# Two attention passes of a graph network: engine loops against groups written out with constant numbers

## The chip, the cores and the metric

The kernel runs on one core of a Trainium2 chip, with all five engines: TensorE (PE in the profile, its weight loads PEld), VectorE (DVE), ScalarE (ACT), GpSimd (POOL) and SyncE (SP), which issues the DMAs. The metric is the device time of one execution in microseconds, the median of several runs.

## The reference, cut to what matters

64 graphs of 128 nodes with 512 features each; eight heads of 64. Everything is float32. The kernel computes

```python
def _attn(q, k, v, mask):                       # per graph and head
    scores = einsum('bhid,bhjd->bhij', qh, kh) * HD ** -0.5
    scores = where(mask[:, None] > 0, scores, -inf)
    return einsum('bhij,bhjd->bhid', softmax(scores), vh)

edge = _ln(_attn(lin(x, n2e_q), lin(x, n2e_k), lin(x, n2e_v), adj^T) + x, norm1)        # pass 1
node = _ln(x + _attn(lin(x, e2n_q), lin(edge, e2n_k), lin(edge, e2n_v), adj), norm2)    # pass 2
out  = _ln(node + lin(gelu(lin(node, ffn_w1)), ffn_w2), norm3)                          # feed-forward
return _layernorm(x + out)
```

## The kernel before, in words

The program is written engine by engine, and every order between engines is a semaphore with a count. Work is tiled into groups of four graphs (512 tokens, `GB` = 4), 16 groups (`NG`) a pass. Two attention passes run one after the other as groups 0 to 15 and 16 to 31, then a feed-forward pass of 16 groups.

To keep float32 accuracy each factor is split into a high and a low part, and each product is three matmuls (high by high, high by low, low by high). One group is four units `u` of two heads. A unit on TensorE is: project the keys and the queries (12 matmuls each, line 877), weigh the values of an earlier unit by its probabilities (line 861), transpose normed tokens (line 843) where they are due, project the values of one graph (line 877), and the score products of the unit (line 928, 12 matmuls, with the low half of the query written at line 755). ScalarE copies the high parts and takes exponentials (line 526), VectorE takes the low parts, masks the scores and takes their maximum (line 766), adds up the weighed values (line 703) and takes statistics (line 708); GpSimd splits values and sources and adds biases. SyncE loads, transposes the probabilities by DMA and stores. TensorE's four projection banks and two score banks are the buffers between it and the others.

Each engine's stream of groups is made by `over_passes` (line 253), which calls `over_groups` (line 104) once for each pass. `over_groups` writes out groups 0 and 1 of the pass with constants, runs six rounds of two groups in a loop of the engine (`Fori`, line 109, the engine's own branch and registers), and writes out the last two. So groups 2 to 13 and 18 to 29 run in loops, and each loop returns to its start five times. Within the loop the group's number is a register value, and each wait's count and each DMA's address is computed from it with register instructions on the engine itself (line 84 and others). Some waits in the loop have a carrier, a small instruction on which the wait on a register hangs: `gate` (line 87) writes one column with a memset on VectorE (line 92), `pool_gate` (line 97) adds one column on GpSimd (line 101). With a constant number both helpers leave the carrier out:

```python
def gate(engine, semaphore, value, scratch):
    if not isinstance(value, int):
        engine.wait_ge(semaphore, value)
        engine.memset(scratch, 0.0)
    else:
        engine.wait_ge(semaphore, value)
```

A group's body asks for its neighbours' passes (`before`, `own`, `after`) because at a pass's edge the next group belongs to the other pass. Group 15 also loads and splits the weights of the second pass. The feed-forward pass calls `over_groups` itself (lines 1098, 1133, 1190, 1301, 1357), with its own loop of six rounds.

Of the kernel before, what the change touches and what calls it, by code (L numbers as in the profile page):

```python
# [32 lines left out]
NG = B // GB  # L33
# [70 lines left out]
def over_groups(engine, body, start=0):  # L104

    body(start, 0)
    body(start + 1, 1)
    with engine.Fori(start // 2 + 1, (start + NG) // 2 - 1) as i:
        body(2 * i, 0)  # L110
        body(2 * i + 1, 1)
    body(start + NG - 2, 0)
    body(start + NG - 1, 1)
# [115 lines left out]
def attention_passes(nc, ctx, m, block, passes, feed_forward, nodes_features, residual, identity_in):  # L229
# [4 lines left out]
    last_group = 2 * NG  # L234
# [15 lines left out]
    def at(group, value):  # L250
        return isinstance(group, int) and group == value

    def over_passes(engine, body):

        for n in range(2):
            def neighbours(group, parity):
                if isinstance(group, int):
                    body(group, parity, (group - 1) // NG, n, (group + 1) // NG)
                else:
                    body(group, parity, n, n, n)  # L260

            over_groups(engine, neighbours, n * NG)
        body(last_group, 0, 1, None, None)

    def sb(n, shape, dtype, where):
# [89 lines left out]
    def weight_in(sp, n, w):  # L355
        sp.dma_start(weight_raw[w][:], passes[n]["w" + w].rearrange("(c p) n -> p c n", p=P)).then_inc(weights_in[w], 16)

    def value_bias_in(sp, n):
        sp.dma_start(bias_v[:], row(passes[n]["bv"])).then_inc(bias_v_in, 16)
# [39 lines left out]
    @block.sync  # L399
    def _(sp):  # L400
        value_weights = passes[0]["wv"].rearrange("(c p) n -> p c n", p=P)
        for c in range(C):
            sp.dma_start(source_raw[:, c, :], source_view[0][:, c, 0:GT]).then_inc(first_source_in[c], 16)
            sp.dma_start(weight_raw["v"][:, c, :], value_weights[:, c, :]).then_inc(first_weight_in[c], 16)
        weight_in(sp, 0, "k")
        weight_in(sp, 0, "q")
        for tile, data in ((identity[:], identity_in), (bias_q[0][:], passes[0]["bq"]), (bias_k[0][:], passes[0]["bk"]),
                           (bias_q[1][:], passes[1]["bq"]), (bias_k[1][:], passes[1]["bk"]),
                           (gain_column[0][:], passes[0]["gain"]), (shift_column[0][:], passes[0]["shift"]),
                           (gain_column[1][:], passes[1]["gain"]), (shift_column[1][:], passes[1]["shift"])):  # L410
            sp.dma_start(tile, data).then_inc(constants_in, 16)
        sp.dma_start(adj[:], passes[0]["adjacency"][:, 0:GB, :]).then_inc(adj_in, 16)
        load_source(sp, 1, 0)
        value_bias_in(sp, 0)
        load_tokens(sp, 0, 0, 0)

        def body(g, parity, before, own, after):
            if ends(g):
                store_turned(sp, g - 2, 1, GB - 1)
                feed_forward.load_bias(sp)  # L420
                turn_probabilities(sp, C * g - 1)
                return
            load_tokens(sp, g, own, 1)
            if not at(g, last_group - 1):
                following = g + 1 - after * NG
                sp.wait_ge(mask_ready, g + 1)
                sp.dma_start(adj[:], passes[after]["adjacency"][:, bass.ds(following * GB, GB), :]).then_inc(adj_in, 16)
            if starts(g):

                sp.wait_ge(weight_lo, 3 * C)  # L430
                for w in "vkq":
                    weight_in(sp, 1, w)
            if own == 1 and after == 1:

                sp.wait_ge(query_ready, C * (g + 1 - NG))
                sp.dma_start(query_raw[:], query_view[:, :, bass.ds((g + 1 - NG) * GT, GT)]).then_inc(query_in, 16)
            if after == 2:

                sp.wait_ge(query_ready, C * NG)
                for n in range(2):  # L440
                    feed_forward.load(sp, n)
            if not starts(g):
                turn_probabilities(sp, C * g - 1)
            if not below(g, 2):
                store_turned(sp, g - 2, own, 3)

            load_tokens(sp, g, own, 2)
            turn_probabilities(sp, C * g)

            load_tokens(sp, g, own, 3)  # L450
            load_source(sp, g + 2, own)
            turn_probabilities(sp, C * g + 1)
            if not starts(g):
                store_turned(sp, g - 1, before, 0)

            if own != after and after == 1:

                sp.wait_ge(weight_lo, 4 * C)
                sp.dma_start(query_raw[:], query_view[:, :, 0:GT]).then_inc(query_in, 16)
                sp.wait_ge(biased, C * NG)  # L460
                value_bias_in(sp, 1)
            if not at(g, last_group - 1):
                load_tokens(sp, g + 1, after, 0)
            if not starts(g):
                store_turned(sp, g - 1, before, 1)
            turn_probabilities(sp, C * g + 2)
            if not starts(g):
                store_turned(sp, g - 1, before, 2)
                if before == 1:
                    store_tokens(sp, g - 1, 1 - parity)  # L470
            if after == 2:
                for n in range(2, 4):
                    feed_forward.load(sp, n)

        over_passes(sp, body)

    def copy_turned(act, g, own, b):
        own = pass_of(g, own)
# [9 lines left out]
    def _(act):  # L488
# [117 lines left out]
                weights_high(1, "q")  # L606
                split_queries(g + 1)

        over_passes(act, body)

    def inverse_spread(pool, g):

# [5 lines left out]
    @block.gpsimd  # L618
    def _(pool):
        nc.gpsimd.memset(half[:], -0.5).then_inc(zeroed, 1)  # L620
        nc.gpsimd.memset(pool_scratch[:], 0.0).then_inc(zeroed, 1)
        pool.wait_ge(zeroed, 6)

        def value_low(g, parity, b):

            pool_gate(pool, proj_split, value_place(g, b) + 1, pool_scratch)
            nc.gpsimd.tensor_copy(v_part[parity][1][:, b, :], v_rest[:, b % 2, :]).then_inc(v_middle_ready, 1)
            pool.wait_ge(v_middle_ready, GB * g + b + 1)
            nc.gpsimd.tensor_tensor(v_part[parity][2][:, b, :], v_rest[:, b % 2, :], v_part[parity][1][:, b, :],  # L629
                                    ALU.subtract).then_inc(values_ready, 1)  # L630

        def split_queries(g):

            for c in range(C):
                pool.wait_ge(query_hi_ready, C * (g - NG) + c + 1)
                nc.gpsimd.tensor_tensor(query_lo[:, c, :], query_raw[:, c, :], query_hi[:, c, :].bitcast(F32),
                                        ALU.subtract).then_inc(query_ready, 1)

        def split_source(g, parity, chunks):
            for c in chunks:  # L640
                pool.wait_ge(source_hi_ready, C * g + C + c + 1)
                nc.gpsimd.tensor_tensor(source_lo[1 - parity][:, c, :], source_raw[:, c, :],  # L642
                                        source_hi[1 - parity][:, c, :].bitcast(F32), ALU.subtract).then_inc(source_ready, 1)

        def add_bias(g, u):
            pool.wait_ge(tokens_in[u], 16 * g + 16)
            nc.gpsimd.tensor_tensor(pair(tokens, u), pair(tokens, u),  # L647
                                    bias_v[:, u * P:(u + 1) * P].rearrange("p (o d) -> p o d", o=1).to_broadcast([P, GB, P]),
                                    ALU.add).then_inc(biased, 1)

        value_low(0, 0, 0)
        pool.wait_ge(bias_v_in, 16)
        add_bias(0, 0)

        def body(g, parity, before, own, after):
            if ends(g):
                return
            value_low(g, parity, 1)
            split_source(g, parity, range(0, 2))
            add_bias(g, 1)  # L660

            value_low(g, parity, 2)
            split_source(g, parity, range(2, 4))
            add_bias(g, 2)

            if not starts(g):
                inverse_spread(pool, g - 1)
            value_low(g, parity, 3)
            if own == 1 and after == 1:
                split_queries(g + 1)  # L670
            add_bias(g, 3)
            if not at(g, last_group - 1):
                value_low(g + 1, 1 - parity, 0)
                if own != after:
                    pool.wait_ge(bias_v_in, 16 * after + 16)
                add_bias(g + 1, 0)

        over_passes(pool, body)

    def centre(dve, g, parity):  # L680
        dve.wait_ge(rstd_ready, g + 1)
# [33 lines left out]
    def _(dve):  # L715
# [117 lines left out]
                weights_low(1, "q")  # L833
                first_queries()

        over_passes(dve, body)

    def turn(pe, g, parity, b):

# [25 lines left out]
    def _(pe):  # L865
# [95 lines left out]
                scores(g, u, 0)  # L961
                scores(g, u, 1)

        over_passes(pe, body)

    final = last_group - 1

# [460 lines left out]
```

## Time and profile before

| what | value |
|---|---|
| time, median of 3 runs | 2949.8 us (2947.25 to 2950.87) |
| the profiled execution | 2950.69 us, its span 2948.9 us |
| TensorE busy (PE) | 2864.6 us, 97% of the span |
| weight loads (PEld) | 2393.6 us, 81% |
| VectorE busy | 1761.7 us, 60% |
| ScalarE busy | 1551.1 us, 53% |
| GpSimd busy | 1118.1 us, 38% |
| bytes moved by DMA | 295.43 MB, mean 100 GB/s |

The profile is of one execution. The span runs from the first to the last instruction. The attention passes fill it up to about 1520 us, the feed-forward the rest; VectorE and ScalarE are far busier in the first part than in the second, so their shares of the whole say little about either. Instructions that a sequencer handles alone (register, branch, semaphore) are marked with a q (DVEq, ACTq, PEldq) and are not counted as busy.

### The profile page before, as it was taken

The page shows a single profiled execution, that of the slowest core. Times are in us where ns is not written, and L with a number is a line of the kernel's source. Part 1 is how long each engine was busy: PE and PEld are TensorE (multiplying, and loading weights), DVE is VectorE, ACT ScalarE, POOL GpSimd, SP SyncE. Part 2 cuts the span into 40 slices and gives each one's busy share as a digit, 9 for nine tenths or more (in the row PEclk, how much of TensorE's full clock was granted, in tenths as well). Part 3 has the DMA queues.
Part 4 walks back from the last instruction along what each step waited for, and adds up shares of the span by engine and source line. Part 5 has one row for each costly group of instructions (what it writes and reads, how often), then busy time and mean ns, then how long its engine had stood idle before and what let it go on. Part 6 is the DMA issues. An engine that isn't in the chain of part 4 may idle for free.

```text
span 2948.9 us, 54948 instructions
## 1 busy us (share of the span) xinstructions
PE 2864.6 (97%) x17920; PEld 2393.6 (81%) x17920; DVE 1761.7 (60%) x5972; ACT 1551.1 (53%) x4138; POOL 1118.1 (38%) x1115
## 2 busy tenths in 40 slices
PE   9999999999899999999979999999999999999997
PEld 7888877888788888888868888888888888888886
DVE  7888888888888888888873333322333332233333
ACT  6777777777787787787864222222222222222221
POOL 3443534344355645546522322333312333321233
PEclk9999999999999999999999999999999999999998
DMA  7554444444566766756664101011101011110101
GB/s 198 125 115 120 118 111 118 114 125 109 149 151 157 180 162 157 175 147 168 162 170 134 57 29 53 33 57 57 57 30 55 33 52 57 57 57 28 58 14 57
DMA packets 487992, 295.43 MB, mean 100 GB/s; under 512 B 278912, under 2 KB 410112, under 8 KB 487808
## 3 DMA queue, kind: packets, MB, share of 16 engines
q1 hardware_dynamic: 487808, 293.49, 37.5%
q14 instruction: 131, 1.07, 0.1%
q8 instruction: 53, 0.87, 0.1%
HBM read 159.21 MB, written 67.11 MB: 77 GB/s over the span
## 4 chain that ended last, share of the span: by engine, by line
PE 80%; DVE 8%; issue 5%; ACT 4%; POOL 1%; DMA 0%; DVEq 0%; SPq 0%; ACTq 0%; POOLq 0%
PE proj L1326 23%; PE proj L877 23%; PE score L1340 12%; PE proj L1340 12%; PE score L928 4%; PE att_out L861 4%; ACT att_probs L526 2%; DVE normed L703 2%; PE att_turn L843 2%; ACT turned L483 1%; DVE att_p_lo L775 1%; DVE att_q_lo L755 1%; DVE att_stats L708 1%; DVE att_k_lo L750 1%; ACT att_p_hi L533 0%
## 5 line engine op out<-in xcount | busy, mean ns | idle before, releaser
L1259 DVE TENSOR_TENSOR hidden_lo<-hidden,hidden_hi 128x512 fp32r<-128x512 f32 x256 | 188.2, 735 | 935.0 <-ACT hidden_hi L1111 935.0
L1118 ACT ACTIVATE hidden<-proj,ffn_bias 128x512 f32<-128x512 f32 x256 | 176.8, 691 | 996.3 <-PE proj L1326 996.3
L526 ACT ACTIVATE att_probs<-att_probs,att_minus_max 128x128 f32<-128x128 f32 x1024 | 397.7, 391 | 169.8 <-DVE att_minus_max L766 169.8
L775 DVE TENSOR_TENSOR att_p_lo<-att_probs,att_p_hi 128x512 f16<-128x512 f32 x256 | 232.5, 947 | 150.1 <-ACT att_p_hi L533 150.1
L101 POOL TENSOR_TENSOR pool_scratch<-pool_scratch 128x1 f32<-128x1 f32 x144 | 38.1, 264 | 698.5 <-DVE ffn_moments L1199 396.4
L1178 POOL TENSOR_TENSOR source_lo<-source_raw,source_hi 128x512 fp32r<-128x512 f32 x60 | 79.3, 1322 | 449.6 <-ACT source_hi L1129 449.6
L766 DVE CUSTOM_DVE_ANT_0 att_probs<-score,att_mask 128x128 f32<-128x128 f32 x1024 | 226.7, 287 | 18.8 <-PE score L928 9.7
L877 PE MATMUL proj<-weight_v_hi,source_hi 128*128 128x512 f32 x512 | 216.1, 422 | 9.9 <-DVE weight_v_lo L724 7.2
L483 ACT ACTIVATE turned<-att_turn,att_shift,att_gain 128x128 f32<-128x128 f32 x512 | 193.0, 458 | 59.2 <-PE att_turn L843 59.2
L642 POOL TENSOR_TENSOR source_lo<-source_raw,source_hi 128x512 fp32r<-128x512 f32 x128 | 163.0, 1296 | 126.7 <-ACT source_hi L549 126.7
L877 PE MATMUL proj<-source_hi,weight_k_hi 128*128 128x512 f32 x512 | 201.0, 393 | 2.3 <-DVE weight_k_lo L724 2.3
L877 PE MATMUL proj<-weight_v_hi,source_lo 128*128 128x512 f32 x512 | 202.4, 395 | 0.0
L877 PE MATMUL proj<-weight_v_lo,source_hi 128*128 128x512 f32 x512 | 201.2, 393 | 0.0
L877 PE MATMUL proj<-source_lo,weight_k_hi 128*128 128x512 f32 x512 | 200.7, 392 | 0.0
L877 PE MATMUL proj<-source_hi,weight_k_lo 128*128 128x512 f32 x512 | 199.3, 389 | 0.0
L1326 PE MATMUL proj<-source_hi,w_lo 128*128 128x512 f32 x512 | 199.2, 389 | 0.0
L1326 PE MATMUL proj<-source_hi,w_hi 128*128 128x512 f32 x512 | 199.2, 389 | 0.0
L1326 PE MATMUL proj<-source_lo,w_hi 128*128 128x512 f32 x512 | 199.2, 389 | 0.0
L526 ACT ACTIVATION_READ_ACCUMULATOR att_probs<-att_probs,att_minus_max 128x1 f32 x1024 | 193.0, 188 | 0.0
L861 PEld LDWEIGHTS att_out<-att_v,att_pt_hi 128*128 128x128 f16 x3072 | 149.2, 98 | 44.5 <-issue 44.5
L647 POOL TENSOR_TENSOR att_tokens<-att_tokens,bias_row 128x512 f32<-128x512 f32 x128 | 181.4, 1417 | 1.0 <-DMA att_tokens<-in_x 1.0
L861 PE MATMUL att_out<-att_v,att_pt_hi 128*128 128x64 bf16 x3072 | 163.9, 193 | 9.1 <-POOL att_v L629 9.1
(149 smaller groups left out, 8358.9 us busy)
## 6 DMA issues: line engine op xcount, KB each, us to landing
att_tokens<-in_x SPq DMA_DIRECT2D x128, 256.0 KB, 3.0
edges_t<-turned SPq DMA_DIRECT2D x64, 256.0 KB, 2.5
source_raw<-edges_t SPq DMA_DIRECT2D x16, 1024.0 KB, 6.1
att_query_raw<-in_x_t SPq DMA_DIRECT2D x16, 1024.0 KB, 6.8
nodes_t<-turned SPq DMA_DIRECT2D x64, 256.0 KB, 2.8
source_raw<-nodes_t SPq DMA_DIRECT2D x16, 1024.0 KB, 6.1
normed<-nodes SPq DMA_DIRECT2D x16, 1024.0 KB, 5.6
ffn_weight_raw<-in_x SPq DMA_DIRECT2D x16, 1024.0 KB, 8.1
```

Source lines behind the costliest of these rows:

```text
L483: last = nc.scalar.activation(turned[:, b % 2, c, :], turn_bank[:, c * P:(c + 1) * P], ACT.Identity, bias=shift_column[own][:, c:c + 1], s ...
L526: nc.scalar.activation(probs[:, j, :], probs[:, j, :], ACT.Exp, bias=minus_max[:, j:j + 1], scale=-1.0, accum_out=row_sum[:, side, j:j + 1 ...
L642: nc.gpsimd.tensor_tensor(source_lo[1 - parity][:, c, :], source_raw[:, c, :], source_hi[1 - parity][:, c, :].bitcast(F32), ALU.subtract). ...
L647: nc.gpsimd.tensor_tensor(pair(tokens, u), pair(tokens, u), bias_v[:, u * P:(u + 1) * P].rearrange("p (o d) -> p o d", o=1).to_broadcast([ ...
L766: nc.vector.tensor_tensor_reduce(out=probs[:, 4 * h + j, :], in0=score_bank[h][:, j * P:(j + 1) * P], in1=mask[:, 2 * h + j // 2, :], scal ...
L775: nc.vector.tensor_tensor(p_lo[:, 4 * h:4 * h + 4, :], probs[:, 4 * h:4 * h + 4, :], p_hi[:, 4 * h:4 * h + 4, :], ALU.subtract).then_inc(p ...
L861: last = nc.tensor.matmul(out, p, value, start=(i == 0), stop=(i == len(products) - 1))
L877: last = nc.tensor.matmul(bank[:], stationary, moving, start=(c == 0 and i == 0), stop=(c == C - 1 and i == 2))
L1118: nc.scalar.activation(hidden[:, c % 2, :], up_bank[c % 2][:], ACT.Gelu, bias=bias_1[:, c:c + 1]).then_inc(activated, 1)
L1259: nc.vector.tensor_tensor(hidden_lo[:, c % 2, :], hidden[:, c % 2, :], hidden_hi[:, c % 2, :].bitcast(F32), ALU.subtract).then_inc(hidden_ ...
L1326: last = nc.tensor.matmul(up_bank[c % 2][:], w, s, start=(i == 0), stop=(i == len(products) - 1))
L1340: last = nc.tensor.matmul(down_bank[b][:], h, w, start=(c == 0 and i == 0), stop=(c == FC - 1 and i == 2))
```

## The change

`over_passes` no longer calls `over_groups`. It writes all 32 groups out with constant numbers, on every engine, in the same order as before; the closing call with `last_group` stays. Since every group's number is now a constant, no wait in the two passes is on a register, no address there is computed by a register, and `gate` and `pool_gate` leave their carriers out in all groups. The neighbours' passes come from the group's number, as they did in the groups written out before. The feed-forward pass keeps its loop.

```diff
-    def over_passes(engine, body):
-
-        for n in range(2):
-            def neighbours(group, parity):
-                if isinstance(group, int):
-                    body(group, parity, (group - 1) // NG, n, (group + 1) // NG)
-                else:
-                    body(group, parity, n, n, n)
-
-            over_groups(engine, neighbours, n * NG)
+    def over_passes(body):
+
+        for group in range(last_group):
+            body(group, group % 2, (group - 1) // NG, group // NG, (group + 1) // NG)
         body(last_group, 0, 1, None, None)
...
-        over_passes(sp, body)
+        over_passes(body)
...
-        over_passes(act, body)
+        over_passes(body)
...
-        over_passes(pool, body)
+        over_passes(body)
...
-        over_passes(dve, body)
+        over_passes(body)
...
-        over_passes(pe, body)
+        over_passes(body)
```

## Rows read from the trace of the kernel before

**Rows 1.** The page: span, busy time of TensorE, chain by engine.
```profile
span 2948.9 us, 54948 instructions
...
PE 2864.6 (97%) x17920; PEld 2393.6 (81%) x17920; DVE 1761.7 (60%) x5972; ACT 1551.1 (53%) x4138; POOL 1118.1 (38%) x1115
...
PE 80%; DVE 8%; issue 5%; ACT 4%; POOL 1%; DMA 0%; DVEq 0%; SPq 0%; ACTq 0%; POOLq 0%
```

**Rows 2.** Timeline of TensorE where group 5 ends: start us, us, instruction.
```profile
289.42 0.28 PE L928 MATMUL score<-att_k_hi,att_q_lo 128*128 128x256 f32 x1
289.54 0.40 PE L877 MATMUL proj<-source_hi,weight_k_hi 128*128 128x512 f32 x1
```

**Rows 3.** Work by stretch: bounds, length, then as the first line names.
```profile
core 0: us, PE busy (x) PEld busy (x) DVE busy (x) ACT busy (x) POOL busy (x), PEclk, DMA share, GB/s
102.43:671.36 568.93, 548.41 (x4419) 462.65 (x4417) 490.12 (x1932) 419.20 (x1296) 246.89 (x276) 1.00 0.48 117
865.48:1425.42 559.94, 547.76 (x4418) 462.58 (x4417) 475.26 (x1932) 443.06 (x1344) 306.47 (x324) 1.00 0.66 164
671.36:717.14 45.78, 45.48 (x371) 38.59 (x369) 40.44 (x154) 35.00 (x108) 19.41 (x18) 1.00 0.51 122
819.70:865.48 45.78, 45.48 (x370) 38.59 (x369) 39.10 (x153) 37.05 (x113) 24.78 (x23) 1.00 0.62 144
1425.42:1471.20 45.78, 45.48 (x370) 38.58 (x369) 39.02 (x152) 37.01 (x112) 24.94 (x24) 1.00 0.67 163
243.43:289.42 45.99, 45.61 (x371) 38.60 (x369) 40.68 (x162) 34.99 (x108) 20.40 (x23) 1.00 0.49 120
289.42:338.94 49.52, 45.87 (x370) 38.48 (x369) 41.15 (x162) 34.85 (x108) 20.73 (x23) 1.00 0.46 112
...
1050.87:1098.70 47.83, 45.89 (x371) 38.51 (x370) 39.59 (x165) 36.90 (x113) 24.88 (x28) 1.00 0.66 162
717.14:819.70 102.56, 94.56 (x738) 79.58 (x737) 87.21 (x318) 80.34 (x236) 38.20 (x36) 0.97 0.52 130
```

**Rows 4.** The loop's line L109, 287 to 295 us: count, min/median/max ns, first and last start.
```profile
L109 ACTq COMPARE_BRANCH  x1: 45/45/45, 288.4 to 288.4; - x1
L109 ACTq FUSED_REGOPS  x1: 78/78/78, 288.6 to 288.6; - x1
...
L109 DVEq COMPARE_BRANCH  x1: 68/68/68, 289.3 to 289.3; - x1
L109 DVEq FUSED_REGOPS  x1: 85/85/85, 292.9 to 292.9; - x1
```

**Rows 5.** The same line, 1048 to 1055 us, ScalarE's instructions.
```profile
L109 ACTq COMPARE_BRANCH  x1: 45/45/45, 1049.8 to 1049.8; - x1
...
L109 ACTq FUSED_REGOPS  x1: 78/78/78, 1053.3 to 1053.3; - x1
```

**Rows 6.** Waits, 102.43 to 671.36 us: total us, times, longest.
```profile
DVE att_dve_scratch L92 <- issue: 15.1, 5, 3.1
...
PE score L928 <- DVE att_q_lo L755: 11.3, 5, 2.4
```

**Rows 7.** Timeline of VectorE where the first loop has ended.
```profile
671.18 0.87 DVE L708 BATCH_NORM_STATS2 att_stats<-normed 128x6 f32<-128x128 f32 x4
671.97 0.28 DVE L766 CUSTOM_DVE_ANT_0 att_probs<-score,att_mask 128x128 f32<-128x128 f32 x1
```

**Rows 8.** The carriers' lines L92 and L101 in the attention passes (100 to 1440 us).
```profile
L92 DVE MEMSET att_dve_scratch<- x288: 59/59/59, 102.8 to 1414.6; 128x1 f32 x144
...
L101 POOL TENSOR_TENSOR pool_scratch<-pool_scratch x120: 185/195/651, 105.7 to 1427.5; 128x1 f32<-128x1 f32 x120
```

**Rows 9.** The page: queues of instruction transfers (packets, MB, share of 16 engines).
```profile
q14 instruction: 131, 1.07, 0.1%
q8 instruction: 53, 0.87, 0.1%
```

**Rows 10.** Work by stretch (columns as in Rows 3): one round of the feed-forward's loop.
```profile
1878.75:2052.83 174.08, 174.08 (x770) 144.14 (x769) 54.55 (x112) 46.16 (x72) 48.46 (x44) 1.00 0.14 48
```

## The prediction

> **What bounds the kernel now.** I read the head of the page first, to know which engine sets the time. TensorE is busy 97% of the 2948.9 us span, and 80% of the chain of work that ended last is its own; 8% is VectorE's and 5% "issue", time in which the engine in the chain waited for nothing that the profile shows [rows 1]. So whatever the change gains must come out of the small rest in which TensorE is late, and the question is which of that rest belongs to the loops.
>
> To find it I cut the two attention passes into groups of four graphs. A group's matmuls end with its last score product, and the next group's key projection follows at once [rows 2]. The table of work by stretch, cut there, holds the same work in every line (370 or 371 matmuls a group) and its first number after the bounds is the time it took [rows 3]. Three groups run outside the loops with nothing special in them (14, 17 and 30, at 671.36, 819.70 and 1425.42): each takes 45.78 us, 45.48 of it with TensorE busy. In the loop of the first pass, a group in the middle of a round (5, at 243.43) takes 45.99 us, and the group into which the loop returns (6, at 289.42) takes 49.52 us. In the loop of the second pass the group after a return (22, at 1050.87) takes 47.83 us. The granted clock is 1.00 in all of these lines, so the clock is no part of the difference.
>
> Then I looked at what happens at a return. The rows of the loop's own line, L109, show VectorE's branch at 289.3 us and its next instruction, a register instruction of the same line, at 292.9 us: some 3.5 us in which its sequencer delivers nothing, though the branch itself lasts 68 ns [rows 4]. ScalarE's branch at 288.4 is followed at 288.6. In the second pass ScalarE's sequencer pauses too, from 1049.8 to 1053.3 [rows 5]. The waits of the first loop show how this reaches TensorE: five waits of VectorE for "issue", 15.1 us in all, one per return, and five of TensorE's score products for the query's low half from VectorE, 11.3 us in all [rows 6]. VectorE has little slack (40.68 us busy of 45.99 in the loop), so a pause of 3 us on it is passed on. Where the first loop ends and code goes straight on, VectorE's last statistics of group 13 (671.18) are followed by the mask of the next unit at 671.97, the same place in the program without the pause [rows 7].
>
> **The loops.** Each pass has 16 groups: two written out, six rounds of two in the loop, two written out. The diff writes all out with constants. Nothing is added to the data path: same matmuls, copies, transfers and waits. What goes is, per pass, five returns, the register instructions and the carriers. What it is worth I take as a difference of stretches: the loop of the first pass holds 12 groups (2 to 13) in 568.93 us; written out they should take 12 x 45.78 = 549.36 us, so 19.57 us go. The second loop (18 to 29) takes 559.94 us, so 10.58 us go [rows 3]. Together 30.15 us. As a check from single groups: five returns of 49.52 - 45.78 = 3.74 and seven groups of at most 0.21 (group 5) make 18.7 to 20.2 us in the first pass; five of 47.83 - 45.78 = 2.05 make 10.3 us in the second and leave 0.3 for its seven others. Both fit the stretches, which I use.
>
> **Register instructions and carriers.** In the loops a wait on a register needs an instruction to hang on. On VectorE that is a memset of one column, 59 ns, 144 of them in the two passes or six a group, so 0.35 us a group; on GpSimd a one-column add of 195 ns in the median [rows 8]. Neither counts by itself: written-out groups have none of the first, and their VectorE is busy 40.44 us against 40.68 us for the group in the loop [rows 3], yet both are under TensorE's 45.78 us. GpSimd is busy at most 25 us of a group in these rows. So beyond the returns the sum gives them only the 0.21 us at most that groups in the middle of a round lose, and this is inside the 30.15 us already. If VectorE were the bound, they would be worth up to 24 x 0.35 = 8.4 us; that is the far end on the good side, and it isn't reached, because TensorE already stands at 45.48 busy of 45.78.
>
> **What is late next.** With the pauses gone TensorE runs against itself. What stays are stretches outside the loops: groups 15 and 16, where the weights of the second pass are split, take 102.56 us instead of 91.56 [rows 3]. The change leaves their code as it is; VectorE and ScalarE arrive there from two written-out groups before and after alike. I take 0, with 3.7 us (one return) to either side, since the trace shows no other passage from one written-out run into that stretch.
>
> **The sum.** The profiled execution took 2950.69 us, span 2948.9 and 1.8 around it. 2950.69 - 30.15 = 2920.5. The median of the runs, 2949.8, lies 0.9 lower: 2919.6 us, 1.0% less.
>
> **Rival 1: the stall belongs to the group pair, not to the return** (no change). The price of a return is then the branch alone: TensorE's waits stay where they are, and a round gives back its 68 ns branch and some register instructions, at most the 0.2 us of a middle group: 12 rounds x 0.2 = 2.4 us, 2947.4 us. For it speaks only that the returns come every second group, as the buffers' parity does. Against it: group 14 follows group 13 across the same parity with no return, and takes 45.78 [rows 3, 7]. The Trainium skill points to this rival: "Advanced Engine Details and Errata", section Control Flow Timing, gives a compare-and-branch about 108 ns. By that figure ten returns would be worth an estimated 1.1 us and the kernel would take about 2948.7 us; the row of the branch itself (68 ns) agrees with the size, the 3.5 us behind it do not. Chance 3%.
>
> **Rival 2: code that is never repeated arrives late** (slower). A loop runs from instructions that are already there (ScalarE's return in 0.2 us); 20 of the 24 groups would now have to be brought in fresh, the other four being first rounds, which were new before too. The place is any engine's sequencer in the middle of a group, the price what an uncovered arrival costs, the 3.5 us of [rows 4]. It decides at 30.15 / 20 = 1.5 us a group; one uncovered arrival a group makes 20 x 3.5 - 30.15 = 40 us more than before, 2990 us. Against it: the written-out groups are fresh code and run at 45.78, and the transfers of instructions take 0.1% of the DMA engines' time on either queue, 1.94 MB together [rows 9], so several times that is still nothing. For it: no stretch longer than four groups has been seen. Chance 5%.
>
> **Rival 3: VectorE cannot hold the pace over sixteen groups** (a smaller gain). It is busy 39.1 to 40.7 of 45.78, and waits besides for others. If a deficit builds up that two or four written-out groups hide, TensorE loses time as it does in the loop. I price it at half a microsecond a group, 24 x 0.5 = 12: 2931.6 us. Against: the groups in the middle of a round, which start with VectorE 3 us behind, catch up at 45.99. Chance 6%.
>
> **Rival 4: the third loop falls out of place** (a smaller gain). The feed-forward keeps its loop, but its code now starts elsewhere. That such a place matters the trace shows: ScalarE's return is quick in the first pass and takes 3.5 us in the second with almost the same body [rows 4, 5]. If a return there begins to stall, five returns at no more than the 3.9 us that one costs in the first pass (19.57 / 5) make up to 19.6 us: 2939.2. Against: in a round of the feed-forward TensorE is busy all of 174.08 us, and VectorE 54.55 us [rows 10], so most of a pause there would be covered. Chance 6%.
>
> **How the numbers follow.** Forecast 2919.6 us at 80%, its own range 2914 to 2926 (3.7 us for the transition and about 2 us for the spread of the runs to either side). To hold the time 8 times in 10 the range takes in most of Rival 3: 2913 to 2932. Faster by over 0.2% (under 2943.9; about what a measurement of this kernel can tell from no change): 80 + 6 + 6 = 92%, less 1% for a mixture that eats the gain: 0.91. Within 0.2%: 0.04. Slower: 0.05.
>
> **What would show it.** Right: every group from 2 to 13 and 18 to 29 at 45.8 us, no branch row of L109 before the feed-forward, no wait of VectorE for "issue" at a group's end, no wait of TensorE's scores for the query's low half. Wrong: written-out groups above 46.5 us, "issue" waits of any engine spread over the groups (Rival 2), waits for VectorE growing from group to group (Rival 3), a feed-forward round above 174.1 us (Rival 4), or steps of 49.5 us every second group (Rival 1).

## The result, and the profile after

The changed kernel takes 2920.17 us (median of 4 runs, 2919.7 to 2921.71) against 2949.8 us before: a ratio of 0.990, 95% interval 0.9888 to 0.9913. Forecast were 2919.6 us, 2913 to 2932. The profiled execution took 2920.29 us, its span 2918.5, which is 30.4 less than before.

The page after, the lines that answer to [rows 1] and [rows 9]:

```profile
span 2918.5 us, 50564 instructions
...
PE 2862.3 (98%) x17920; PEld 2396.2 (82%) x17920; DVE 1744.8 (60%) x5684; ACT 1551.6 (53%) x4138; POOL 1094.2 (37%) x995
...
q8 instruction: 111, 1.82, 0.2%
q14 instruction: 94, 0.77, 0.1%
...
PE 94%; ACT 2%; DVE 2%; issue 1%; DMA 0%; SPq 0%; POOLq 0%; POOL 0%; DVEq 0%; ACTq 0%
```

TensorE now makes 94% of the chain, 80% before, and "issue" fell from 5% to 1%. The transfers of instructions are worth a look: one queue (q8) moves twice as much as before. It is TensorE's, as the runs below show: it stays at 53 packets wherever TensorE keeps its loops of two groups. The other queue (q14) moves less, 94 packets against 131, although the other engines' code is longer now; with VectorE alone back in its loops it moves 130. A loop whose code has to be brought in again for each round moves more than the same groups written out.

Work by stretch of the kernel after (columns as in [rows 3]), in the order: groups 2 to 13, groups 18 to 29, group 14, groups 15 and 16, groups 6 and 22, which followed a return before, and a round of the feed-forward:

```profile
103.03:652.39 549.36, 545.81 (x4418) 463.03 (x4417) 481.25 (x1792) 419.98 (x1296) 232.72 (x216) 1.00 0.52 122
846.03:1395.38 549.35, 545.80 (x4418) 463.01 (x4417) 468.57 (x1790) 443.60 (x1344) 297.15 (x265) 1.00 0.69 168
652.39:698.17 45.78, 45.48 (x370) 38.58 (x369) 40.09 (x150) 35.00 (x108) 19.40 (x18) 1.00 0.52 122
698.17:800.26 102.09, 94.69 (x739) 79.08 (x737) 87.97 (x317) 80.08 (x236) 38.00 (x36) 0.97 0.52 131
...
286.15:331.93 45.78, 45.48 (x370) 38.59 (x369) 40.09 (x150) 35.00 (x108) 19.39 (x18) 1.00 0.52 119
1029.15:1074.92 45.77, 45.47 (x370) 38.58 (x369) 39.01 (x151) 36.96 (x112) 24.76 (x23) 1.00 0.70 168
1848.34:2022.42 174.08, 174.08 (x770) 144.19 (x768) 54.55 (x112) 46.15 (x72) 48.45 (x44) 1.00 0.14 48
```

Every group that ran in a loop takes what the written-out groups took before: 549.36 and 549.35 us for twelve, against 568.93 and 559.94. The two stretches give 30.16 us of the 30.4; the rest is mainly 0.5 us less in groups 15 and 16, 0.2 less in group 31 and 0.6 more at the start. VectorE's timeline at the end of group 5, the place of [rows 2] and [rows 4], has no gap:

```profile
285.21 0.87 DVE L702 BATCH_NORM_STATS2 att_stats<-normed 128x6 f32<-128x128 f32 x4
286.00 0.27 DVE L760 CUSTOM_DVE_ANT_0 att_probs<-score,att_mask 128x128 f32<-128x128 f32 x1
```

### The profile page after: what moved, and what is told of

It reads as the page before. It is cut to its first block, busy times and chain, and to the rows that moved or that the text cites. A ratio compares the mean times of both kernels' runs of the same rounds, so it can differ in the third digit from the quotient of the medians.

```text
span 2918.5 us, 50564 instructions
## 1 busy us (share of the span) xinstructions
PE 2862.3 (98%) x17920; PEld 2396.2 (82%) x17920; DVE 1744.8 (60%) x5684; ACT 1551.6 (53%) x4138; POOL 1094.2 (37%) x995
## 4 chain that ended last, share of the span: by engine, by line
PE 94%; ACT 2%; DVE 2%; issue 1%; DMA 0%; SPq 0%; POOLq 0%; POOL 0%; DVEq 0%; ACTq 0%
PE proj L871 34%; PE proj L1320 24%; PE score L1334 12%; PE proj L1334 12%; PE score L922 6%; PE att_out L855 5%; PE att_turn L837 2%; ACT turned L477 1%; ACT att_probs L520 0%; DMA ffn_weight_raw<-in_w 0%; DVE normed L697 0%; DVE ffn_stats L1217 0%; DMA att_weight_v_raw<-in_n2e_v_w 0%; DVE att_p_lo L769 0%; DVE att_stats L702 0%
## 5 line engine op out<-in xcount | busy, mean ns | idle before, releaser
L769 DVE TENSOR_TENSOR att_p_lo<-att_probs,att_p_hi 128x512 f16<-128x512 f32 x256 | 212.3, 868 | 150.7 <-ACT att_p_hi L527 150.7
L621 POOL CAST att_v<-att_v_rest 128x512 bf16<-128x512 f32 x128 | 95.6, 747 | 400.6 <-DVE att_v_rest L736 400.6
```

The source lines that it names most:

```text
L769: nc.vector.tensor_tensor(p_lo[:, 4 * h:4 * h + 4, :], probs[:, 4 * h:4 * h + 4, :], p_hi[:, 4 * h:4 * h + 4, :], ALU.subtract).then_inc(p ...
```

## The experiments

The theory: an engine's sequencer pauses at a loop's return, because the code it returns to has to be brought in again, and TensorE waits for that engine. The rivals: the step belongs to the pair of groups; registers and carriers are the price; TensorE's own loop is. Streams of different engines are independent, so each engine can be given its loop or not by itself. All kernels with loops in the passes use this, made from the changed kernel:

```diff
-    def over_passes(body):
+    def over_passes(body, engine=None):
 
-        for group in range(last_group):
-            body(group, group % 2, (group - 1) // NG, group // NG, (group + 1) // NG)
+        if engine is None:
+            for group in range(last_group):
+                body(group, group % 2, (group - 1) // NG, group // NG, (group + 1) // NG)
+        else:
+            for n in range(2):
+                def neighbours(group, parity):
+                    if isinstance(group, int):
+                        body(group, parity, (group - 1) // NG, n, (group + 1) // NG)
+                    else:
+                        body(group, parity, n, n, n)
+
+                over_groups(engine, neighbours, n * NG)
         body(last_group, 0, 1, None, None)
```

The fences of stretches below have the columns of [rows 3]; the first line of each is groups 2 to 13, the second groups 18 to 29, if nothing else is said. 549.36 us is the time of twelve groups without any loss.

**VectorE alone written out.** `over_passes(body, sp)`, `(body, act)`, `(body, pool)` and `(body, pe)`; VectorE calls `over_passes(body)`.

> Only VectorE's stream is written out in both attention passes; SyncE, ScalarE, GpSimd and TensorE keep their loops with their registers. Theory A (the pause of VectorE's sequencer at the loop's return is the cost, ScalarE's pause adds in the second pass): in the first pass the group after a return falls from 49.5 us to 46.0 or less and the stretch of groups 2 to 13 from 568.9 to 549.4 to 552; in the second pass ScalarE still pauses about 3.5 us at each return, so that its stretch stays between 549.4 and 559.9; in all 2920 to 2932 us. Rival B (the step of every second group belongs to the pair of groups, or to TensorE's own loop): the steps of 49.5 us stay, 2946 to 2950 us.

Measured: 2925.53 us, ratio to before 0.9915 (0.9898 to 0.9932).

```profile
102.47:652.71 550.24, 545.70 (x4419) 462.93 (x4418) 485.86 (x1791) 419.65 (x1296) 243.77 (x276) 1.00 0.51 121
846.80:1402.53 555.73, 547.43 (x4418) 462.75 (x4417) 468.84 (x1790) 442.98 (x1344) 306.34 (x324) 1.00 0.65 165
```

ScalarE's rows of the loop's line at a return of the second pass (count, min/median/max ns, first and last start):

```profile
L109 ACTq COMPARE_BRANCH  x1: 45/45/45, 1030.3 to 1030.3; - x1
L109 ACTq FUSED_REGOPS  x1: 78/78/78, 1032.8 to 1032.8; - x1
```

One engine's loop, undone, takes 18.7 of the 19.6 us out of the first pass, with TensorE still in its loop. In the second pass ScalarE still pauses, 2.5 us here, and 6.4 us stay. The step belongs neither to the pair of groups nor to TensorE's loop. Written out, VectorE loses its memsets along with its returns; the runs on the carriers below put both kinds together at 3.5 us in these twelve groups, so by far the most of the 18.7 us belongs to the returns.

**VectorE and ScalarE written out.** As above, with ScalarE's call without its engine too.

> VectorE and ScalarE written out; SyncE, GpSimd and TensorE keep their loops. Theory A: no pausing engine is left in a loop; what is left is the 0.05 to 0.21 us that TensorE's register instructions cost a group, 24 groups, so 2920.5 to 2925 us, both stretches 549.4 to 552 us. Rival B: 2946 to 2950 us. Rival C (register instructions and the loops of the other engines carry a good part of the gain): 2930 us or more.

Measured: 2919.32 us, 0.9899 (0.9882 to 0.9915).

```profile
102.08:651.44 549.36, 545.81 (x4419) 462.99 (x4418) 485.03 (x1791) 419.66 (x1296) 244.50 (x276) 1.00 0.51 121
843.48:1392.84 549.36, 545.82 (x4418) 462.99 (x4417) 470.61 (x1791) 443.54 (x1344) 308.46 (x324) 1.00 0.65 167
```

The whole gain, with SyncE, GpSimd and TensorE in loops, on registers, and GpSimd's carriers in place. TensorE's loop and registers cost nothing to the hundredth of a microsecond, where 0.05 to 0.21 us a group had been expected.

**VectorE alone in the loop.** Only VectorE calls `over_passes(body, dve)`.

> The reverse: all engines written out, VectorE alone keeps its loops with its registers and carriers. Theory A: first pass as before less what the other engines' registers cost, 566 to 569 us for groups 2 to 13; second pass with VectorE's pause alone, 552 to 560 us; in all 2939 to 2950 us. Rival B with TensorE's loop as the cause: 2920 to 2923 us.

Measured: 2941.71 us, 0.9973 (0.9963 to 0.9983).

```profile
102.67:666.85 564.18, 550.33 (x4419) 465.25 (x4418) 484.55 (x1932) 418.48 (x1296) 233.92 (x216) 0.99 0.50 119
858.88:1415.06 556.18, 547.90 (x4419) 462.59 (x4417) 474.33 (x1932) 442.49 (x1344) 293.40 (x265) 1.00 0.69 166
```

The waits that name it (engine and line that waits, whom for: us, times, longest), over the span:

```profile
DVE att_dve_scratch L92 <- issue: 33.7, 10, 4.7
...
PE score L932 <- DVE att_q_lo L759: 14.5, 11, 3.0
```

And the group after the second return of the first pass (group 6):

```profile
287.25:337.62 50.37, 47.05 (x371) 39.81 (x369) 41.32 (x165) 34.85 (x108) 19.35 (x18) 0.97 0.46 109
```

Ten waits for "issue", five returns in each pass, 3.4 us each on average. With them 14.8 us are lost in the first pass, a little less than expected, and 6.8 in the second. Not all of the 14.8 us is waiting: in this group and in group 8 the granted clock fell to 0.50 (1.2 of 2.4 GHz) for 3.4 us each, with 6.2 us of TensorE's work in the two places together, so that an estimated 3 us are slower matmuls behind the pauses. The second pass, with its clock at 1.00, shows that pauses of two engines don't simply add: VectorE's alone 6.8, ScalarE's alone 6.4, both 10.6.

**The carriers put back.** In `gate` and `pool_gate` of the changed kernel the test on the value goes:

```diff
-    if not isinstance(value, int):
-        engine.wait_ge(semaphore, value)
-        engine.memset(scratch, 0.0)
-    else:
-        engine.wait_ge(semaphore, value)
+    engine.wait_ge(semaphore, value)
+    engine.memset(scratch, 0.0)
...
-    if not isinstance(value, int):
+    if True:
         engine.tensor_tensor(scratch[:, 0:1], scratch[:, 1:2], scratch[:, 2:3], ALU.add)
```

> The changed kernel with the carriers put back in all groups: the memset behind each of gate's waits on VectorE and the one-column add behind each of pool_gate's waits on GpSimd, now on constants (also in the feed-forward's groups outside its loop). Theory A: they lie beside TensorE, 2919.5 to 2922 us. Rival D (VectorE is so near the bound that its carriers count, six of 59 ns in each of 32 groups): up to 11 us more, 2931 us.

Measured: 2928.79 us, 0.9929 (0.9912 to 0.9945): 8.6 us more than the changed kernel. The theory's part on the carriers falls.

```profile
104.19:657.01 552.82, 547.38 (x4419) 462.70 (x4418) 489.18 (x1933) 419.20 (x1296) 243.72 (x276) 1.00 0.51 121
853.03:1402.39 549.36, 545.81 (x4418) 463.03 (x4417) 475.40 (x1935) 443.59 (x1344) 308.17 (x325) 1.00 0.69 168
```

And the wait that came with them, over the span (engine and line that waits, whom for: us, times, longest):

```profile
PEld att_out L852 <- POOL att_v L620: 11.4, 22, 1.2
```

The second pass has no loss at all, the first 3.5 us in twelve groups; the rest of this execution's 7.5 us lies mainly in groups 14 to 17 (2.4) and ahead of group 2 (1.2). In the changed kernel the wait shown here is 0.3 us, once. It names GpSimd's parts of the values, which GpSimd makes from the rest that VectorE writes: a chain of both engines. Which of the two carriers counts was asked next.

**One kind of carrier at a time.** The two parts of the diff above, each alone.

> The changed kernel with only gate's memsets on VectorE put back in all groups; GpSimd has no adds. The run with both carriers took 8.6 us more than the changed kernel and had its groups of the first pass at 46.07 us. Theory D1 (VectorE's 0.35 us a group is what counts, since VectorE hands the value's rest to GpSimd late): 2924 to 2929 us, groups of the first pass above 45.9 us. Rival D2 (GpSimd's adds count): 2919 to 2922 us.

> The changed kernel with only pool_gate's one-column adds on GpSimd put back in all groups. Theory D1: 2919 to 2922 us, groups at 45.78. Rival D2: 2924 to 2929 us.

Measured: with VectorE's memsets 2920.63 us, 0.9902 (0.9886 to 0.9919); with GpSimd's adds 2921.86 us, 0.9909 (0.9893 to 0.9926). Groups 2 to 13 of the one and of the other:

```profile
102.81:652.17 549.36, 545.84 (x4419) 463.03 (x4417) 484.78 (x1937) 419.16 (x1296) 232.95 (x216) 1.00 0.53 122
```

```profile
102.62:651.98 549.36, 545.84 (x4419) 462.99 (x4418) 485.00 (x1793) 419.20 (x1296) 243.31 (x276) 1.00 0.53 122
```

Neither theory holds. Either kind alone costs groups 2 to 13 nothing (nor groups 18 to 29), and the wait for GpSimd's values stays at 0.8 us in the one run and 1.7 in the other; both together cost 0.29 us a group on average (552.82 - 549.36, over twelve). The reading is that each alone fits into the slack of the chain and both overrun it; how much slack there is, and at which point, wasn't measured. Where the passes meet there is less of it: group 16 takes 52.21 us in the changed kernel, 52.51 with the memsets, 52.93 with the adds and 53.27 with both.

**Rounds of four groups.** VectorE alone in the loop as before, `over_groups` replaced by:

```diff
+def over_fours(engine, body, start=0):
+    body(start, 0)
+    body(start + 1, 1)
+    with engine.Fori(start // 4, start // 4 + 3) as i:
+        for k in range(4):
+            body(4 * i + 2 + k, k % 2)
+    body(start + NG - 2, 0)
+    body(start + NG - 1, 1)
```

> All engines written out but VectorE, whose loop in each pass now has three rounds of four groups instead of six rounds of two: two returns a pass instead of five, the same 24 groups on registers with their carriers. Theory A (a fixed price per return): the excess of the run with rounds of two (564.2 - 549.4 = 14.8 us in the first pass, 556.2 - 549.4 = 6.8 us in the second) falls to two fifths, 5.9 and 2.7 us: stretches 555.3 and 552.1 us, in all 2926 to 2932 us. Rival C (register instructions and carriers in the loop are the price): as with rounds of two, 2939 to 2945 us.

Measured: 2942.11 us, 0.9973 (0.9962 to 0.9984), as much as with rounds of two.

```profile
102.36:655.65 553.29, 546.66 (x4418) 462.85 (x4417) 483.63 (x1935) 419.03 (x1296) 232.97 (x216) 1.00 0.52 121
849.32:1413.41 564.09, 550.47 (x4418) 466.53 (x4417) 471.36 (x1932) 443.19 (x1344) 295.19 (x265) 0.99 0.67 163
```

The first pass goes the way the theory said, and further: 3.9 us for two returns, where five cost 14.8 and 5.9 were expected. The second missed: it lost 14.7 us at two returns, 7.4 each. VectorE's timeline at the first of them, and the rows of the lines that its sequencer runs there (L120 is the loop, L91 the first wait's register):

```profile
1030.21 0.87 DVE L723 BATCH_NORM_STATS2 att_stats<-normed 128x6 f32<-128x128 f32 x4
1039.62 0.06 DVE L92 MEMSET att_dve_scratch<- 128x1 f32 x1 [8.54 <-issue]
```

```profile
L120 DVEq COMPARE_BRANCH  x1: 56/56/56, 1030.3 to 1030.3; - x1
L120 DVEq FUSED_REGOPS  x1: 98/98/98, 1033.7 to 1033.7; - x1
```

```profile
L91 DVEq ALU_OP  x2: 40/40/40, 1033.9 to 1040.1; - x2
```

Branch at 1030.3; two register instructions at 1033.7 and 1033.9; then nothing until the memset at 1039.62. The sequencer paused twice. The group after this return, a stretch within it, and what TensorE waited for in the group:

```profile
1032.44:1085.52 53.08, 47.55 (x370) 40.13 (x369) 38.62 (x165) 36.86 (x113) 23.66 (x23) 0.94 0.55 145
1045.00:1051.80 6.80, 3.97 (x15) 3.72 (x16) 6.68 (x32) 5.20 (x15) 3.74 (x3) 0.50 0.93 251
...
PE score L943 <- DVE att_q_lo L770: 5.2, 1, 5.2
```

So the 7.3 us of this group have two parts: TensorE stood idle for 5.2 us, and during this wait the granted clock fell to 0.50 (1.2 of 2.4 GHz) for 6.8 us. The 4.0 us of matmuls that follow in that stretch ran at the lower clock, which is an estimated 2 us more. The two pauses made a fixed price per return doubtful, and place the next suspect.

**The same, its code moved on by 61 instructions.** At the head of VectorE's stream a wait that is met is repeated (two waits make one instruction):

```diff
         dve.wait_ge(constants_in, 9 * 16)
-        dve.wait_ge(zeroed, 6)
+        for _ in range(122):
+            dve.wait_ge(zeroed, 6)
```

> As the run in which VectorE alone loops in rounds of four, with 61 instructions (waits that are long met) put ahead of VectorE's first group. That run lost 7.3 us at each return of the second pass where its first pass lost 2: its sequencer delivered two instructions after the first pause and paused again, 5.7 us. Theory F (the return's target lay at the end of a unit of code that arrives as one, so that the next unit had to be waited for too; place decides): moved by 61 instructions the second pause goes, second stretch from 564.1 to 551 to 553.5 us, first stretch about as it was (552 to 556), in all 2926 to 2932 us. Rival H (the second pass loses more by its own load on the DMA engines): 564 us stays, 2940 to 2944 us.

Measured: 2932.32 us, 0.9941 (0.9925 to 0.9958).

```profile
106.79:659.90 553.11, 546.68 (x4419) 462.81 (x4418) 482.52 (x1935) 418.66 (x1296) 232.67 (x216) 1.00 0.53 121
855.25:1406.23 550.98, 546.42 (x4419) 462.66 (x4417) 473.50 (x1932) 442.73 (x1344) 295.59 (x265) 1.00 0.68 167
```

The second stretch fell from 564.1 to 551.0 us by moving code whose work is the same; the first stayed. At the return that had paused twice the first pause is as long as before (1036.2 to 1039.8 us), and the memset now follows it at 1040.06. Place it was, and not the second pass's load. Of the 13.1 us, about 4 are the clock's (2 at each return, by the estimate above): here it is 1.00. The first line also starts later (106.79 against 102.36), mostly the price of the waits at the head, and groups 15 and 16 took longer, so that the total came out just above what was expected.

**ScalarE's code moved on by 61 instructions.** The kernel with VectorE alone written out, and on ScalarE:

```diff
-        act.wait_ge(zeroed, 6)
+        for _ in range(122):
+            act.wait_ge(zeroed, 6)
```

> As the run with VectorE alone written out, with 61 instructions (waits that are long met) put ahead of ScalarE's first group, so that both of its loops lie 61 instructions further on in its code; the work is the same. 
Measured: 2923.52 us, 0.9908 (0.9891 to 0.9925). ScalarE's rows of the loop's line at a return of the first pass, and at one of the second:

```profile
L109 ACTq COMPARE_BRANCH  x1: 45/45/45, 285.9 to 285.9; - x1
L109 ACTq FUSED_REGOPS  x1: 78/78/78, 288.6 to 288.6; - x1
```

```profile
L109 ACTq COMPARE_BRANCH  x1: 45/45/45, 1028.5 to 1028.5; - x1
L109 ACTq FUSED_REGOPS  x1: 78/78/78, 1028.8 to 1028.8; - x1
```

```profile
103.52:654.06 550.54, 545.89 (x4418) 463.28 (x4417) 480.51 (x1789) 418.60 (x1296) 244.24 (x276) 1.00 0.51 121
846.10:1396.44 550.34, 545.82 (x4418) 463.30 (x4417) 470.73 (x1791) 443.57 (x1344) 307.69 (x324) 1.00 0.65 167
```

The two loops changed places: the first now pauses 2.7 us, the second returns in 0.3 us, and the second stretch fell from 555.7 to 550.3 us. The first pass hides ScalarE's new pause almost wholly (550.24 before, 550.54 here). What is left in the second (550.34 against 549.36) is 0.08 us a group, with ScalarE in a loop that doesn't pause.

**A longer round on VectorE in the feed-forward.** The changed kernel, in the loop's groups:

```diff
             for c in range(FC):
+                if not isinstance(g, int) and c >= 8:
+                    for _ in range(30):
+                        dve.wait_ge(m.norm_in, 2 * 16)
```

> The changed kernel, with 240 instructions more in each round of VectorE's loop in the feed-forward: waits that are long met, so the round's code on VectorE grows from 190 instructions to 430, the length of the attention loop's round (436), and its work stays. Theory A (a return pauses when the round's code is too long to be kept): VectorE's branch there is followed by its next instruction after 3 to 4 us instead of 0.3 us. TensorE has the whole round full and VectorE is busy a third of it, so the time stays or grows little: 2919 to 2925 us. If such a pause were passed on whole as in the attention passes, five of 3.9 us: 2940 us. Rival E (the pause comes from what VectorE has in flight at that place, not from the code's length): the returns stay at 0.3 us, 2919 to 2922 us.

Measured: 2919.89 us, 0.9893 (0.9877 to 0.991). VectorE's rows of the loop's line at a return of the feed-forward, first in the changed kernel, then here, and a round here:

```profile
L109 DVEq COMPARE_BRANCH  x1: 67/67/67, 2025.2 to 2025.2; - x1
L109 DVEq FUSED_REGOPS  x1: 74/74/74, 2025.5 to 2025.5; - x1
```

```profile
L109 DVEq COMPARE_BRANCH  x1: 62/62/62, 2026.5 to 2026.5; - x1
L109 DVEq FUSED_REGOPS  x1: 74/74/74, 2029.6 to 2029.6; - x1
```

```profile
1849.90:2023.98 174.08, 174.08 (x770) 144.19 (x769) 54.55 (x112) 46.14 (x72) 48.45 (x44) 1.00 0.15 48
```

Longer code alone makes the pause, 3.1 us where there were 0.3; and where VectorE has two thirds of the round free it costs nothing.

**The feed-forward written out as well.** `over_groups` of the changed kernel becomes `for group in range(start, start + NG): body(group, group % 2)`.

> The changed kernel with the feed-forward's groups written out as well, so that no loop is left. Theory A (a loop whose return does not pause costs TensorE nothing): its rounds are at 174.08 us with TensorE busy all of it, so nothing to win, 2918.5 to 2922 us. Rival C (loops and registers cost by themselves): 24 groups of attention gave 30 us, so 12 more would give several us, 2905 to 2917 us.

Measured: 2919.2 us, 0.9895 (0.9878 to 0.9911). Nothing to win there: TensorE fills those rounds, and no return in them had paused. That a loop without a pause is free everywhere doesn't follow; ScalarE's cost 0.07 to 0.08 us a group in the attention passes (first pass with VectorE alone written out, second pass with ScalarE's code moved).

**TensorE alone in rounds of four.** `over_passes(body, pe)` with `over_fours`, the others written out.

> All engines written out but TensorE, whose loops have three rounds of four groups: some 3070 instructions a round where the rounds of two had 1532 and returned within 0.3 us. Theory A (a return pauses only where the round's code is too long to be kept): if TensorE keeps less than 3070, its two returns a pass pause about 3 us each, of which the near 2 us are covered by which its sequencer is ahead of its matmuls there, so 1 to 2 us a return: 2923 to 2928 us. If it keeps them, 2919 to 2921 us.

Measured: 2925.71 us, 0.9918 (0.9901 to 0.9934). TensorE's branch row over the passes, and group 6, which follows a return:

```profile
L120 PEldq COMPARE_BRANCH  x6: 83/3974/4290, 283.3 to 1399.5; - x6
```

```profile
285.78:333.18 47.40, 45.75 (x371) 38.65 (x370) 40.10 (x150) 35.09 (x108) 19.39 (x18) 1.00 0.55 121
```

With rounds twice as long TensorE's sequencer pauses too, some 4 us, which the profile shows as the branch's own time (83 ns where the loop ends). Of it 1.6 us reach the matmuls (47.40 - 45.78), as its sequencer is ahead of them (the branch starts at 283.3 us, the group's matmuls end at 285.78). The Trainium skill states the mechanism in "Runtime: NRT & Kernel Launch", section Instruction fetch mechanics: a taken branch to code outside the current window forces that code to be fetched before execution can go on. The same section of the Trainium skill gives the memory for code as 512 instructions on most engines and 2048 on TensorE. The runs agree for TensorE (rounds of 1532 instructions return without a pause, rounds of 3060 pause). For the others that size alone doesn't decide here: rounds of 430 and 436 instructions pause though they are under 512, and those of 338 and 348 pause or not by place.

## Why the prediction was right, step by step

**Right, and shown.** That the loss lies in the loops: written out, every group of both stretches takes 45.78 us, and the stretches come out within 0.02 us of the forecast 549.36. That within the loops the pause of VectorE's sequencer at the return is what reaches TensorE in the first pass: VectorE's loop alone brings 14.8 us of the first pass back (about 3 of them by the clock), and its removal alone takes 18.7 of 19.6 away. That ScalarE's pause counts in the second pass: 6.4 us remain with it, none without; with its loop kept but its pauses gone, 1.0. That place in the code makes it pause or not, which the prediction read from two rows [rows 4, 5], was shown by moving the code. That the total lies within 0.6 us of the forecast is in part luck: the four runs scatter by 2 us.

**Right in size, wrong in its reason.** The prediction put the 0.21 us that a group in the middle of a round loses down to register instructions and carriers together, and held that carriers don't count by themselves; the expectation for the run with VectorE and ScalarE written out gave 0.05 to 0.21 us of it to TensorE's registers. TensorE's loop and registers cost nothing (VectorE and ScalarE written out: 549.36). With VectorE written out, a group of the first pass still took 0.07 us more on average (550.24 - 549.36, over twelve); this went when ScalarE was written out too. And the carriers do have a price: both kinds together 0.29 us a group in groups 2 to 13, nothing in groups 18 to 29, 8.6 us in the whole kernel where they stand in all groups. The step that failed is the one that compared each engine's busy time with TensorE's 45.78 us. VectorE at 40 us and GpSimd at 20 us of 45.78 look free, but the values pass through both in turn, and TensorE waits for the end of that chain. A count was misread too: [rows 8] has 288 memsets on VectorE in the two passes, not 144 (VectorE's instructions fell by 288, from 5972 to 5684). That is twelve a group, 0.71 us and not 0.35, and the far end of 8.4 us would have been 17; the expectation for the run with the carriers put back took the same six. Neither error cost the forecast anything, because the sum was made from whole stretches and not from parts.

**The rivals.** Rival 1 (the pair of groups) fell at the first kernel; the branch is as short as its row said, but the code behind it is what had to be paid for. The Trainium skill gives a compare-and-branch about 108 ns in "Advanced Engine Details and Errata", section Control Flow Timing. The rows here have 45 ns on ScalarE, 50 to 68 on VectorE and about 208 on TensorE, and none of these sizes is the price of a return that pauses. Rival 2 (fresh code late) did not show: the groups of both stretches take 45.78 us. Rival 3 did not either (it put VectorE's busy time at 39.1 to 40.7 us a group; [rows 3] has 39.0 to 41.2). Rival 4 was possible, but priced too high: a return of the feed-forward made to pause on VectorE (3.1 us) cost nothing, where up to 3.9 us had been set.

**Groups 15 and 16.** The forecast took 0 for them, and they took 0.5 us less than before in the profiled execution. In that of the kernel with VectorE and ScalarE written out, group 15 took 1.6 us less still. Its code is the same; the clock is not. Group 15 in the changed kernel, then there:

```profile
698.17:748.05 49.88, 47.12 (x371) 39.89 (x369) 42.53 (x153) 37.50 (x114) 19.40 (x18) 0.97 0.55 138
697.22:745.50 48.28, 45.53 (x371) 38.68 (x369) 41.34 (x153) 37.39 (x114) 18.98 (x18) 1.00 0.57 142
```

In both TensorE stands idle for 2.8 us in this group. In the first the granted clock then falls to 0.50 for 3.4 us, in the second it doesn't. Why it did so in one execution and not in the other is open.

**Left open.** The 0.5 us of groups 15 and 16, and why VectorE's pauses differ between returns (2.9 to 5.2 us from the branch to the next instruction with VectorE alone in the loop). Why both carriers together cost the second pass's loop nothing wasn't followed either.

## What to carry to other kernels

Look at each engine's rows of the loop's own line: a gap of microseconds between the branch and the next register instruction (on TensorE a branch of microseconds) is a return that pauses, and it costs what the bound engine then waits, and what the clock takes if it falls behind the wait. Write out the loops of the engines that pause and have little slack (here two of five gave the whole gain); leave the others. Shorter rounds may do as well, but weren't tried. Price a change by stretches of equal work inside and outside the loop; and judge an engine's slack along the chain that it stands in, not by its busy share alone.

## What the runs showed of the hardware

- A return that pauses costs the sequencer 2.4 to 5.2 us on VectorE and ScalarE and 4.0 to 4.4 us on TensorE, from the branch to the next instruction of the loop's line; one that doesn't pause takes 0.15 to 0.35 us. Lengthening a round's code without changing its work (190 to 430 instructions on VectorE) made its returns pause.
- Whether a round of about 340 instructions on ScalarE pauses at its return depends on its place: 61 instructions ahead of it turned one loop's pauses on and the other's off.
- One return can pause twice: 3.4 us, two instructions, 5.7 us. Moving the code by 61 instructions took 13.1 us out of that pass (564.09 to 550.98), about 4 of them the clock's.
- A pause can cost more than its wait: while TensorE stood idle for 5.2 us behind the double pause, the granted clock fell to 0.50 for 6.8 us, and the matmuls that followed began at that clock. After 2.8 us in group 15 it fell for 3.4 us in one kernel's execution and not in another's.
- Two small carriers on two engines, each free alone in these groups, cost 0.29 us a group together in groups 2 to 13, and nothing in groups 18 to 29.
